# Two-layer attention and expert kernel: first attention scored in two 64-row halves of the array

**Profiler page.** How to read it: one execution, slowest core, us unless ns; L and a number is a source line. 1 busy time by engine, 2 the same in 40 slices (tenths; PEclk the granted TensorE clock), 3 DMA queues, 4 the chain that set the end, 5 groups by cost and what they waited for, 6 DMA issues and landing times. The chain is left out here.

```text
span 1550.6 us, 29888 instructions
## 1 busy us (share of the span) xinstructions
PE 1363.5 (88%) x8924; PEld 1144.1 (74%) x8924; DVE 1016.5 (66%) x2075; ACT 892.9 (58%) x2894; POOL 640.7 (41%) x521
## 2 busy tenths in 40 slices
PE   3888888888888986989089999999999987699998
PEld 3666666666666666967068888888888876699998
DVE  5989999989999855612646665666566642544444
ACT  2777777777877743323256666666666652433333
POOL 1555555555555515000555665566556640500000
PEclk9999999999999986999599999999999996799999
DMA  8400000000000021311200000000000003000000
GB/s 250 128 12 11 20 10 10 10 10 10 20 10 11 1 83 51 111 45 57 75 8 4 8 3 4 3 7 3 3 3 3 1 0 112 4 11 10 7 10 14
DMA packets 41131, 44.90 MB, mean 29 GB/s; under 512 B 4368, under 2 KB 38647, under 8 KB 40816
## 3 DMA queue, kind: packets, MB, share of 16 engines
q1 hardware_dynamic: 39536, 40.04, 8.3%
q0 software_dynamic: 1536, 4.13, 0.8%
HBM read 35.83 MB, written 8.39 MB: 29 GB/s over the span
## 5 line engine op out<-in xcount | busy, mean ns | idle before, releaser
L329 POOL TENSOR_TENSOR probs<-probs,rden 128x1024 f32<-128x1024 f32 x128 | 242.6, 1895 | 249.0 <-DVE rden L556 247.1
L472 ACT ACTIVATE probs<-ps_s,neg_max 128x256 f32<-128x256 f32 x512 | 234.4, 468 | 10.0 <-DVE neg_max L543 9.6
L1319 POOL TENSOR_TENSOR a_cos<-a_cos,a_sin 128x512 f32<-128x512 f32 x96 | 124.4, 1296 | 96.2 <-DVE a_sin L1572 96.2
L392 PE MATMUL ps_pT<-ident,probs 128*128 128x128 f32 x1024 | 136.7, 277 | 28.3 <-DVE o_w L550 26.8
L543 DVE TENSOR_REDUCE neg_max<-ps_s 128x4 f32<-128x1024 f32 x128 | 156.8, 1225 | 5.0 <-PE ps_s L379 1.3
L392 PEld LDWEIGHTS ps_pT<-ident,probs 128*128 128x128 f32 x1024 | 111.3, 142 | 46.1 <-issue 39.8
L379 PE MATMUL ps_s<-ctx_split,q_split 128*128 128x256 f32 x1024 | 144.2, 284 | 1.0 <-ACT probs L472 1.0
L405 PE MATMUL ps_o<-o_w,ctx_T 128*64 128x256 f32 x1024 | 138.8, 392 | 0.6 <-ACT heads L487 0.6
L1502 ACT ACTIVATE a_probs<-a_ps_s,a_neg_max 128x128 f32<-128x128 f32 x256 | 90.4, 366 | 84.0 <-DVE a_neg_max L1579 84.0
L379 PEld LDWEIGHTS ps_s<-ctx_split,q_split 128*128 128x128 f32 x1024 | 132.1, 192 | 2.0 <-issue 1.6
L1425 PE MATMUL a_ps_y<-o_w,a_heads 128*128 128x256 f32 x512 | 122.9, 383 | 2.9 <-ACT a_heads L1510 2.9
(11 more groups left out here) (259 smaller groups left out, 3544.2 us busy)
## 6 DMA issues: line engine op xcount, KB each, us to landing
w<-L_ffn_W SPq DMA_DIRECT2D x4, 1408.0 KB, 12.4
ctx_twice<-ctx SPq DMA_DIRECT2D x32, 128.0 KB, 2.7
x_all<-x SPq DMA_DIRECT2D x4, 512.0 KB, 6.0
ctx_tile<-ctx SPq DMA_DIRECT2D x16, 128.0 KB, 2.0
w<-L_ffn_W SPq DMA_DIRECT2D x2, 1024.0 KB, 14.5
expert_rows<-zero SPq DMA_DIRECT2D x16, 128.0 KB, 6.1
o_w<-L_xattn_wo SPq DMA_DIRECT2D x2, 1024.0 KB, 8.9
q_w<-L_xattn_wq SPq DMA_DIRECT2D x1, 2048.0 KB, 7.5
```

The lines of the kernel that those rows point to most:

```text
L329: nc.gpsimd.tensor_tensor(p3, p3, rden[:, j % 4, :].unsqueeze(2).to_broadcast([P, 4, D]), ALU.mult).then_inc(probs_ready, 1)
L392: last = nc.tensor.transpose(ps_pT[:, r, kb, qb * P:(qb + 1) * P], probs[:, j % 4, 2 * r + qb, kb * P:(kb + 1) * P], ident[:])
L472: last = nc.scalar.activation(probs[:, j % 4, c, :], ps_s[:, j % 2, c, :], ACT.Exp, bias=neg_max[:, j % 4, c:c + 1], scale=1.0, accum_out= ...
L1319: nc.gpsimd.tensor_tensor(turned_cos[:, n], turned_cos[:, n], turned_sin[:, n], ALU.add).then_inc(summed_up, 1)
```

**Old kernel.**

- time, median of 2 runs: 1559.33 us (1558.38 to 1560.27)
- span of the profiled execution: 1550.6 us
- TensorE busy over the span: 1363.5 us, 88%
- VectorE busy: 1016.5 us, 66%
- ScalarE busy: 892.9 us, 58%
- GpSimd busy: 640.7 us, 41%
- first attention, read from the instructions in the trace: about 25 to 570 us

**Task.**

```python
def _L0_xattn_ref(x, context, W_q, W_kv, W_out, b_out):   # 8 heads of 64
    xs, cs = jnp.swapaxes(x, 1, 2), jnp.swapaxes(context, 1, 2)   # (32, 256, 64)
    q = xs @ W_q
    k, v = jnp.split(cs @ W_kv, 2, axis=-1)
    ...                                                    # split into heads
    attn = softmax(einsum('bhqd,bhkd->bhqk', q * 64 ** -0.5, k), axis=-1)
    out = einsum('bhqk,bhkd->bhqd', attn, v)
    return jnp.swapaxes(out @ W_out + b_out, 1, 2)

x = x + _L0_xattn_ref(_layernorm(x), ctx_2048, ...)
x = x + _L0_ffn_ref(_layernorm(x), ...)
x = x + _L1_xattn_ref(_layernorm(x), ctx_2048, ...)
x = x + _L1_ffn_ref(_layernorm(x), ...)
```

**Modification.** Queries are kept in place: their high and low parts are two tiles of 128 rows, where the first head has rows 0 to 63 and the second rows 64 to 127. The scores of one head use the 64 rows of the array in which its queries lie, three products (high by high, low by high, high by low) instead of two of 128 rows. The two heads alternate and write to different banks. The wait for the probabilities of unit j-3 stands among the scores. Each transpose of 128 by 128 becomes two of 64 rows, into two banks. The copy of the heads moves from ScalarE to VectorE, the normalisation of the rows from VectorE to ScalarE, and the subtraction that gives their low part from VectorE to GpSimd. The stacked rows for the projection are put in place by four DMAs of 64 KB a tile, on SyncE's queue: those of tile 0 ahead of the prefetch of the experts' weights, those of tile 1 behind it. The wait for the zeroed table goes to the end of the stage.

```diff
         eps_done = s.sem(f"eps_done_{label}")
         sqrt_done = s.sem(f"sqrt_done_{label}")
+        rstd_done = s.sem(f"rstd_done_{label}")
...
+                nc.vector.reciprocal(rstd[:], rstd[:]).then_inc(rstd_done, 1)
+                if shift is not None:
+                    dve.wait_ge(rstd_done, 1)
+                    nc.vector.scalar_tensor_tensor(shift[:], mean_var[:, :, 0], -1.0, rstd[:], ALU.mult, ALU.mult)
...
+        x_parts = [s.sb(f"x0_{n}", [P, 2, D], F32R) for n in ("high", "low")]
         x_split = s.sb("x_split", [P, 2, 2, D], F32R)
-        q_split = s.sb("q_split", [P, 4, 2, D], F32R)
+        q_parts = [s.sb(f"q0_{n}", [P, 4, D], F32R) for n in ("high", "low")]
...
-        ps_pT = s.ps("ps_pT", [P, 2, 2, D])
+        ps_pT = s.ps("ps_pT", [P, 2, 2, 2, 2, E0])
...
+        def turned_half(j, half):
+            blocks = probs_T[:, j % 2].rearrange("p r k (q h n) -> p (r k q) h n", q=2, h=2)
+            return blocks[:, :, half, :]
...
+                def place_rows(i, k):
+
+                    t = 2 * i + k
+                    sp.wait_ge(x_parted, t + 1)
+                    wait(sp, q_done, UNITS * (t - 1))
+                    for b in range(2):
+                        own = slice(b * S, (b + 1) * S)
+                        for part in range(2):
+                            place = slice((b ^ part) * S, (b ^ part) * S + S)
+                            sp.dma_start(x_split[place, k, b, :].bitcast(F32),
+                                         x_parts[part][own, k, :].bitcast(F32)).then_inc(x_placed[k], 16)
+
+                place_rows(0, 0)
                 prefetch(sp)
+                place_rows(0, 1)
...
                         load_context(sp, ctx_in, 2 * i + k, k, ctx_tile, ctx_twice, ctx_loaded)
+                        place_rows(i, k)
+                finish(sp)
...
+                def part_rows(i, j):
+
+                    t, k = tile_of(i, j), j // UNITS % 2
+                    pool.wait_ge(x_high, t + 1)
+                    wait(pool, x_placed[k], 64 * (i + j // BODY0))
+                    nc.gpsimd.tensor_tensor(x_parts[1][:, k, :], xn[:, k, :], x_parts[0][:, k, :],
+                                            ALU.subtract).then_inc(x_parted, 1)
...
+                    if j % UNITS == 2 and exists(i, j + UNITS):
+                        part_rows(i, j - 2 + UNITS)
...
+                part_rows(0, 0)
...
-                    pe.wait_ge(x_parted, 2 * t + b + 1)
-                    wait(pe, q_ready, 2 * g)
+                    pe.wait_ge(x_placed[k], 64 * (i + j // BODY0 + 1))
+                    wait(pe, q_ready, g)
...
-                def score(i, j):
-                    g, k, b = BODY0 * i + j, j // UNITS, j % 2
-                    pe.wait_ge(q_ready, 2 * (g + 1))
-                    pe.wait_ge(ctx_parted, 2 * tile_of(i, j) + b + 1)
-                    wait(pe, exp_ready, g - 1)
-                    for r in range(2):
-                        for qb in range(2):
-                            for part in range(2):
-                                last = nc.tensor.matmul(ps_s[:, j % 2, 2 * r + qb, :],
-                                                        q_split[:, j % 4, r, qb * P:(qb + 1) * P],
-                                                        ctx_split[:, k, b, part, :], start=(part == 0), stop=(part == 1))
-                    last.then_inc(scores_done, 1)
-
-                def turn_probs(i, j):
+                def probs_are_ready(i, j):
+
                     g = BODY0 * i + j
                     pe.wait_ge(probs_ready, g + 1)
                     wait(pe, turned_a, g)
                     wait(pe, turned_d, g)
+
+                def score(i, j):
+                    g, k, b = BODY0 * i + j, j // UNITS, j % 2
+                    pe.wait_ge(q_ready, g + 1)
+                    pe.wait_ge(ctx_parted, 2 * tile_of(i, j) + b + 1)
+                    wait(pe, exp_ready, g - 1)
+                    for qb in range(2):
+                        for n, (q, c) in enumerate(((0, 0), (1, 0), (0, 1))):
+                            if qb == 1 and n == 2 and exists(i, j - 3):
+                                probs_are_ready(i, j - 3)
+                            for r in range(2):
+                                rows = slice(r * E0, (r + 1) * E0)
+                                last = nc.tensor.matmul(ps_s[:, j % 2, 2 * r + qb, :],
+                                                        q_parts[q][rows, j % 4, qb * P:(qb + 1) * P],
+                                                        ctx_split[rows, k, b, c, :], start=(n == 0), stop=(n == 2))
+                    last.then_inc(scores_done, 1)
+
+                def turn_probs(i, j):
+                    if not exists(i, j + 3):
+                        probs_are_ready(i, j)
                     for r in range(2):
                         for kb in range(2):
                             for qb in range(2):
-                                last = nc.tensor.transpose(ps_pT[:, r, kb, qb * P:(qb + 1) * P],
-                                                           probs[:, j % 4, 2 * r + qb, kb * P:(kb + 1) * P], ident[:])
+                                for half in range(2):
+                                    rows = slice(half * E0, (half + 1) * E0)
+                                    last = nc.tensor.transpose(ps_pT[:, half, r, kb, qb, :],
+                                                               probs[rows, j % 4, 2 * r + qb, kb * P:(kb + 1) * P],
+                                                               ident[rows, rows])
...
+                def normalise_rows(i, j):
+                    t, k = tile_of(i, j), j // UNITS % 2
+                    wait(act, x_parted, t - 1)
+                    nc.scalar.activation(xn[:, k, :], x_all[:, t, :], ACT.Identity,
+                                         bias=column(shift, t), scale=column(rstd, t)).then_inc(xn_ready, 1)
+
                 def keep_x_high(i, j):
...
-                    wait(act, q_done, UNITS * (t - 1))
-                    for b in range(2):
-                        r = slice(b * S, (b + 1) * S)
-                        nc.scalar.copy(x_split[r, k, b, :], xn[r, k, :]).then_inc(x_high, 1)
+                    wait(act, x_placed[k], 64 * (i + j // BODY0))
+                    nc.scalar.copy(x_parts[0][:, k, :], xn[:, k, :]).then_inc(x_high, 1)
...
-                    nc.scalar.copy(q_split[0:E0, j % 4, 0, :], ps_q[0:E0, 0, :]).then_inc(q_high_a, 1)
+                    nc.scalar.copy(q_parts[0][:, j % 4, :], ps_q[:, 0, :]).then_inc(q_high, 1)
...
-                    nc.scalar.copy(probs_T[:, j % 2, 0], ps_pT[:, 0]).then_inc(turned_a, 1)
-
-                def copy_heads(i, j):
-                    t, b = tile_of(i, j), j % 2
-                    act.wait_ge(pv_done, BODY0 * i + j + 1)
-                    wait(act, out_done, t - 1)
-                    nc.scalar.copy(heads[j // UNITS % 2][:, b, j // 2 % 4, :], ps_o[:]).then_inc(heads_ready, 1)
+                    nc.scalar.copy(turned_half(j, 0), ps_pT[:, 0].rearrange("p r k q n -> p (r k q) n")).then_inc(turned_a, 1)
...
-                    if exists(i, j - 4):
-                        copy_heads(i, j - 4)
+                    if j % UNITS == 0 and exists(i, j + UNITS):
+                        normalise_rows(i, j + UNITS)
...
                 def part_q(i, j):
 
                     g = BODY0 * i + j
-                    dve.wait_ge(q_high_a, g + 1)
+                    dve.wait_ge(q_high, g + 1)
                     wait(dve, scores_done, g - 3)
-                    nc.vector.tensor_copy(q_split[E0:P, j % 4, 1, :], ps_q[E0:P, 0, :]).then_inc(q_high_d, 1)
-                    nc.vector.tensor_tensor(q_split[E0:P, j % 4, 0, :], ps_q[0:E0, 0, :], q_split[0:E0, j % 4, 0, :],
+                    nc.vector.tensor_tensor(q_parts[1][:, j % 4, :], ps_q[:, 0, :], q_parts[0][:, j % 4, :],
                                             ALU.subtract).then_inc(q_ready, 1)
-                    dve.wait_ge(q_high_d, g + 1)
-                    nc.vector.tensor_tensor(q_split[0:E0, j % 4, 1, :], ps_q[E0:P, 0, :], q_split[E0:P, j % 4, 1, :],
-                                            ALU.subtract).then_inc(q_ready, 1)
+
+                def copy_heads(i, j):
+                    t, b = tile_of(i, j), j % 2
+                    dve.wait_ge(pv_done, BODY0 * i + j + 1)
+                    wait(dve, out_done, t - 1)
+                    nc.vector.tensor_copy(heads[j // UNITS % 2][:, b, j // 2 % 4, :], ps_o[:]).then_inc(heads_ready, 1)
...
-                    nc.vector.tensor_copy(probs_T[:, j % 2, 1], ps_pT[:, 1]).then_inc(turned_d, 1)
+                    nc.vector.tensor_copy(turned_half(j, 1), ps_pT[:, 1].rearrange("p r k q n -> p (r k q) n")).then_inc(turned_d, 1)
...
                     if exists(i, j - 3):
                         copy_turned(i, j - 3)
-                    if j % UNITS == 0 and exists(i, j + UNITS):
-                        normalise_rows(i, j + UNITS)
```

(41 more changed lines are left out.)

**Predicted.** The prediction took TensorE alone to bound the changed first attention at 3.55 us a unit, 0.6 less over 128 units, 77 us. With 8 us charged for the start, 1559 - 77 + 8 = 1490 us, range 1435 to 1550.

**Effect.** New time over old: 0.9246, so faster.

The changed kernel takes 1440.7 us (1439.52 to 1441.89, 2 runs) against 1559.33 us, a ratio of 0.9246 (0.9225 to 0.9268): 119 us less. The profiled execution has a span of 1437.7 us, 113 less than before.

A forecast was written before the change was run, and what follows sets the result against it.

The forecast's parts named there:

- Both engines bound the stage, tied to each other: First attention, steady part: 4.17 us a unit, VectorE works 3.81, TensorE 3.67 and waits about half a microsecond for VectorE.
- VectorE comes to about 3.1 us a unit: First attention: VectorE loses two query splits (2 x 0.43) and 0.26 of row splitting, gains the heads' copy at 0.4.
- TensorE falls only to 3.4 us, with 0.15 of gaps beside it: First attention: TensorE then bounds alone at about 3.4 us; with some 0.15 of gaps, 3.55 us a unit, 0.6 less.
- the sixteen small transposes at 0.07 us each: First attention: 16 half transposes a unit take 1.1 us, where 8 full ones took 1.07.
- The scores were put at 0.83 us: First attention: 12 smaller score matmuls a unit at 0.07 us each, where 8 took 1.10 us.
- The halves don't overlap, and the kernel ends near 1700 us: Rival in TensorE's array: 28 matmuls a unit at 0.13 us each, 1.6 us more; slower by over 2% had 0.12.
- The halves overlap fully, VectorE bounds at 3.1 us, and the time is near 1440 us: Rival in TensorE's array: transposes take half their time, VectorE bounds; no chance of its own given.
- The start costs 8 us: Tile 1's rows, wanted at about 46 us, wait behind experts' weights in queues full until after 50; with later prefetch, 8 us.

**Why the prediction was right, and where its terms were off.**

The main cause of the 119 us is that VectorE's list became shorter: with only the lists of VectorE and the engines beside it changed, and TensorE's matmuls of the kernel before in number, size, order and waits (for the timing alone: its scores mix the two heads' queries), the kernel took 1490.1 us, 0.9566 of the time before, 68 of the 119 us. TensorE went from 176 to 200 busy us in 200. That it was VectorE's list and not another's rests on two things: in the kernel before, TensorE's waits ended with VectorE's work (of 35.5 us without work in 300, 16.6 before its copy of the transposed probabilities was done and 18.6 before its query split), and two passes given back to VectorE alone cost the changed kernel 58 us. The second cause is the overlap of two 64-row halves of the array, above all in the transposes: the 51 us that are left of the 119. The shares hold in this order of counting; the other order was run only in part. With the two halves kept and two of VectorE's passes given back the kernel took 1499.1 us, 60 less than before.

Below, a unit is two heads of one batch entry, of which the stage has 128.

**Both engines bound the stage, tied to each other.** Right. The unit of 4.17 us was longer than either VectorE's 3.81 or TensorE's 3.67, and either shortened alone gives only a part: TensorE's work kept and VectorE's list shortened 3.49 us, TensorE's work made smaller and two passes given back to VectorE 3.59 us, both shortened 3.12 us.

**VectorE comes to about 3.1 us a unit.** Too high: 259.2 busy us over 96 units are 2.7. Half of the difference is the normalisation of the rows, which the sum left out though it went to ScalarE (1.63 us a tile on VectorE, 0.2 a unit). The other half is that neighbouring passes now overlap more: their means add up to 3.03 us a unit for 2.70 busy, where it was 3.92 for 3.81. The copy of the heads, for one, starts at 302.54 and takes 0.42 us, and the query split behind it starts at 302.87. Since VectorE didn't bound after the change, the error cost nothing. Which of the passes taken from VectorE counted most was run only for the two query splits; the rows' share was not run by itself.

**TensorE falls only to 3.4 us, with 0.15 of gaps beside it.** This step failed, and it made the forecast 49 us too high. The prediction put the sixteen small transposes at 0.07 us each, 1.1 us, from sixteen small matmuls in alternating halves at the start of the kernel before. In the steady part of the changed kernel the sixteen take 0.66 busy us, and 0.58 from their start to that of the values. The rate was that of the lower clock. The first line is the group the rate came from; the others are the changed kernel's sixteen transposes in a stretch with a granted clock of 0.50, and that stretch in the windows view:

```profile
10.40 1.08 PE L165 MATMUL ps_b<-wo_in,wT 64*64 64x64 f32 x16
```

```profile
40.62 1.08 PE L438 MATMUL ps_pT<-ident,probs 64*128 64x64 f32 x16
```

```profile
40.50:41.50 1.00, 1.00 (x20) 1.00 (x18) 0.62 (x1) 0.65 (x4) 0.73 (x1) 0.50 1.12 412
```

Both take 1.08 us, and in both the instructions start two by two, 0.107 us from one pair to the next; at a granted clock of 1.00 a pair follows the last by 0.062. The windows view prints 1.00 at 10 us too, but the first clock record of that trace is at 31.8 us. Eight score matmuls at 28.21, before that record and also printed 1.00, take 1.91 us where they take 1.10 at 302, and stand 0.213 us apart instead of 0.117. So the overlap of the halves was in that group in full, and its clock made the rate too high: twelve small transposes shortly before it, all in one half, start one by one, also 0.107 us apart. The group wasn't the only one with alternating halves either. Thirty-two small matmuls right before it, by the program, change the half of the rows at every fourth instruction and the half of the columns at every second. They start four by four, 0.107 us apart, and took about half as long each:

```profile
9.49 1.13 PE L161 MATMUL ps_a<-wT 64*64 64x64 f32 x32 [1.05 <-DVE wT L177]
```

In the sum the transposes were to cost 0.03 us a unit more than before (1.1 for 1.07) and cost 0.42 less (0.58 for 1.00 from start to start). That is 0.45 a unit, 58 us. The gaps of 0.15 didn't come either: TensorE is busy 99% of the steady part. Against this, the matmuls' shape now changes before the scores, which costs 0.09 us a unit.

The scores were put at 0.83 us and take 0.82, by luck: the same 0.07 us was used for matmuls with 256 columns where the rate came from 64, and the lower clock of the one stood in for the length of the other (a pair every 0.107 us and every 0.117).

**The halves don't overlap, and the kernel ends near 1700 us.** That rival was about the right danger: with everything on one half the kernel takes 1603.9 us, 3% more than before. Its price of 0.13 us for each of 28 matmuls was too high for the sixteen transposes, which in one half start 0.062 us apart. With the overlap, two matmuls in two halves take the time of one. The Trainium skill, page "TensorEngine Tiling (Array Packing)", section "Key Properties", says that different tiles can run weight loads and matmuls in parallel; the trace agrees, 0.82 against 1.52 us for the same twelve scores.

**The halves overlap fully, VectorE bounds at 3.1 us, and the time is near 1440 us.** This rival has the measured time, 1440.7 us, and it was right about the transposes. It had the wrong engine as the bound: TensorE is busy 198.9 of 200 us, at 3.12 us a unit, and VectorE 172.6.

**The start costs 8 us.** Right in kind, sized too small, and with half of the reason. It cost 12: with tile 1's rows put in place ahead of the weights the kernel took 1428.5 us. The prediction saw full DMA queues. The trace shows that the rows were ready at 44.9 us, and that SyncE came to issue them only at 54.8, because it was still issuing sixteen DMAs of zeros at 0.6 us each; the four issues then took until 57.2, and TensorE got the rows at 60.2. TensorE then worked at the lower clock at first: the granted clock was 0.51 from 60 to 65 us, and 1.00 in the same stretch of the kernel with the rows ahead.

**The scores in halves.** They save TensorE nothing by themselves: with full transposes, the kernel with halved scores took 1502.0 us and the one with eight scores of 128 rows 1485.5. What the halved form brings is elsewhere. It lets the queries stay in the rows where they are, which takes two passes of 0.43 us a unit from VectorE, and it stands next to transposes of the same shape.

The sum, as measured: 1.05 us a unit less over 128 units, 134 us, less 12 at the start, 122 beside the 119 of the runs. Against the prediction, the transposes gave 58 us more and the gaps that didn't come 18. The change of shape before the scores took 12 back, the scores 4, and rounding the sum of 3.58 us a unit to 3.55 another 4. That is 56 us, and 52 with the 4 more of the start, beside the 49 by which the forecast was too high.

**What to carry to other kernels.**

Where two engines are each busy for some 90% of a loop and wait for each other, price the cut on each alone and on both; here the shorter list of the copying engine alone gave 68 of the 119 us. Packing two 64-row halves pays by the overlap of the halves and not by the smaller matmul (163 us of difference), and alternating them was 39 us better than one half after the other. A rate taken from a trace holds at the clock of its moment: before one is carried from the start of a kernel into its steady part, compare a matmul of known shape at both places, since the clock column can print 1.00 where nothing was recorded. A small transfer that the loop waits for goes ahead of the bulk loads on its queue, since the issuing engine's own time (0.6 us a DMA here) delays it even when the data is ready.

**What the runs showed of the hardware that was not expected.**

- Two halves don't start strictly in the order of the program. With all scores and transposes of one half ahead of those of the other, two transposes of rows 0 to 63 started at 303.18 us, before the last two scores of rows 64 to 127 at 303.29 and 303.41, and the kernel lost only 39 us of the 163 that no overlap costs. The ends in the trace are modelled, the starts are what this rests on.
- A change between 64-row and 128-row matmuls leaves about 0.1 us. From the last projection group to the scores it is 0.43 us into 64-row scores and 0.34 into 128-row ones; from the last scores to the transposes 0.21 where the shape changes and 0.12 where it doesn't. The second pair of scores then starts 0.22 us after the first, and the later ones 0.12 apart. The Trainium skill, "TensorEngine Tiling (Array Packing)", section "Key Properties", says that changing the tiling mode drains TensorE; these gaps agree. They account for the slow mixture: with halved scores and full transposes it is 2.36 us from the last projection group to the values, with neither halved 2.25, which over 128 units is 15 of the 16.5 us between 1502.0 and 1485.5.
- A pass of VectorE over 128 rows of 256 took as long as one over 64 rows: 0.42 us for the new query split, 0.42 to 0.43 for each of the three old ones.
- TensorE's clock in the first stretch of the kernel was the lower one, though the profile prints 1.00 there. The same sixteen small transposes of the changed kernel took 1.08 busy us at a granted clock of 0.50 and 0.66 at 1.00; sixteen small matmuls at 10.4 us took 1.08.
